# Float32r scores from stacked query and key parts in two small-attention layers

## The chip, the cores and the metric

The kernel runs on one core of a Trainium2 chip. The metric is the time of one execution in microseconds of the device (us); of several runs the median counts. Matrix products run on TensorE (PE, its weight loads as PEld), and VectorE (DVE), ScalarE (ACT) and GpSimd (POOL) work beside it; SP and ACT start most transfers.

## The reference, cut to what matters

Four blocks, each a cross-attention and a feed-forward part, act on `x` (4 sequences of 512 tokens, 128 wide) with a context of 77 rows for each sequence. The eight parts are numbered l = 0 to 7. Layers 4 and 6 are the two attentions of 16 heads with 8 numbers each:

```python
q = (x @ Wq.T).reshape(B, LQ, 16, 8).transpose(0, 2, 1, 3)     # layer 4: no bias
q, k = _rope(q), _rope(k)                                      # layer 4: x*cos + x_rot*sin
scores = jnp.einsum('bhqd,bhkd->bhqk', q, k)
probs = softmax(scores);  out = einsum('bhqk,bhkd->bhqd', probs, v) @ Wo.T
...
scores = einsum('bhqd,bhkd->bhqk', Q, K) * 8 ** -0.5           # layer 6: Q, K, V have a bias
scores = jnp.where(mask == 0, -1e9, scores)                    # and a mask
```

Layer 3 is a mixture of experts of which each token takes two; layer 5 is a network that couples each token with a mean over the sequence; layer 7 is a mixture over all experts.

## The kernel before, in words

The program handles the four sequences in two passes ("pairs") of two, s = 0 and 1; the second pass runs the same instructions about 695 us later. A function `schedule` writes one list of steps for a pair, and each engine walks that list in its order, taking from a table of its own the function of the step's name. So what two engines do in one step is bound by semaphores (`filled`, `free`, `rotated`, `heads_ready` and so on), and on one engine the order of the list is the order of execution.

`small_attention(l, between)` runs layers 4 and 6. A layer has 16 units k = 0 to 15, in the order of s, tile t of 128 queries, and half hf of the heads: a unit is 128 queries by eight heads by 77 keys, so 616 scores. In step k stand: `scores(k)` (PE), `less_max(k)` (DVE: maximum, line 1604, and subtraction, 1608), `exp(k-1)` (ACT), `turn_heads` or `project_tile` of an older tile, `mix_values(k-3)` (PE: ten records with 72 columns, `arenaD,arenaB`), and `turn_probs(k-2)` (PE: five transposes, `w_first,probs`; ACT: two copies into `arenaB`, line 1173). `between` adds other work at given k. Step k = 8 of layer 4 is different: there `between` comes after the transposes of unit 6 and ahead of `scores(8)`.

The scores (lines 869 to 881) multiply queries of all 16 heads, 128 rows = 16 heads x 8, with a block matrix `kbd[s]` in which each head's keys have their own 77 columns and zeros in the other heads' rows; one unit takes two float32 matmuls of 308 columns, each of which the trace shows as two records. Layer 6 adds two matmuls of type float32r (names `barred,ident_r`) that bring the mask. The rotated queries and the keys lie in `qh` (s = 0) and `kh` (s = 1).

`project_context(l, s)` makes keys and values: PE (about line 1091) multiplies the context, DVE (1841 to 1858) rotates the keys or adds their bias and copies the values, POOL (1427 to 1432) multiplies the keys by the 16-column `block` into `kbd[s]` and marks `heads_ready`. `project_queries(l, s)` (DVE 1860 to 1874) takes the queries from PSUM: three operations in layer 4 (cosine, sine, sum; mark `rotated`), one in layer 6. In layer 4 the queries of s = 0 come in step m = 33 of layer 3's list of rows, ahead of the last copies of layer 3's outputs (`row_out`, line 1821), which ACT sends to memory (`outs_dram`); eight gathers on POOL (line 1461) bring them back, and DVE's `combine` (line 1826) adds them in step k = 6 of layer 4. In layer 6 context and queries of s = 0 come at n = 20 of layer 5's list (`cycle` steps) and those of s = 1 in step k = 6.

## Time and profile before

| | |
|---|---|
| median of 3 runs | 1418.81 us (1414.2 to 1424.22) |
| profiled execution, span | 1422.1 us |
| PE busy | 1311.4 us, 92% |
| PEld busy | 1082.2 us, 76% |
| DVE busy | 759.2 us, 53% |
| ACT busy | 704.6 us, 50% |
| POOL busy | 205.3 us, 14% |
| chain that ended last, by engine | PE 75%, DVE 11%, ACT 5%, POOL 3% |

The span is that of one execution taken by the profiler, 0.2% over the median of the runs. Busy shares are means over the whole; a matmul's end is modelled, and a row "x10" joins ten instructions of a kind. In the chain each piece is followed back to what released it.

### The profile page before, as it was taken

What the parts mean: (1) busy time and instruction counts of PE and PEld (TensorE: products, weight loads), DVE (VectorE), ACT (ScalarE), POOL (GpSimd) and SP (SyncE); (2) the same over time, 40 slices, a digit from 0 to 9 for tenths busy, and PEclk for the clock granted to TensorE, in tenths of its full rate; (3) what the DMA queues carried; (4) which work ended last, traced back from release to release, by engine and by line L of the source; (5) the groups of instructions that cost most, each with busy time, mean ns of one, the idle gap of its engine ahead of it and who ended that gap; (6) DMA issues with size and microseconds to landing.
All of it is one profiled execution on the core that took longest, in us unless ns stands there. A gap on an engine that the chain in (4) does not pass through costs nothing.

```text
span 1422.1 us, 23276 instructions
## 1 busy us (share of the span) xinstructions
PE 1311.4 (92%) x8544; PEld 1082.2 (76%) x8544; DVE 759.2 (53%) x2099; ACT 704.6 (50%) x1486; POOL 205.3 (14%) x195
## 2 busy tenths in 40 slices
PE   6898899999988988999988989999999989899998
PEld 4696577778986766879966866777788967587898
DVE  6575544565417647744257825545643366576532
ACT  4563455555534354445457535555554335545453
POOL 1054100002142001000012610000203220010000
PEclk9899999999999899999999999999999979999999
DMA  7000000004483100000000000000228530000000
GB/s 275 1 1 1 1 1 1 1 1 162 119 291 108 57 1 0 6 1 16 1 16 1 1 1 1 1 1 1 73 90 270 165 139 0 1 1 2 0 9 8
DMA packets 30381, 64.87 MB, mean 46 GB/s; under 512 B 3358, under 2 KB 19008, under 8 KB 29504
## 3 DMA queue, kind: packets, MB, share of 16 engines
q1 hardware_dynamic: 15728, 49.56, 10.0%
q10 hardware_dynamic: 12496, 9.62, 2.1%
q0 software_dynamic: 2048, 4.20, 0.9%
q8 instruction: 72, 1.18, 0.3%
q14 instruction: 37, 0.30, 0.1%
HBM read 54.33 MB, written 9.04 MB: 45 GB/s over the span
## 4 chain that ended last, share of the span: by engine, by line
PE 75%; DVE 11%; ACT 5%; POOL 3%; issue 3%; DMA 3%; SPq 0%; DVEq 0%; POOLq 0%; ACTq 0%
PE psum L773 65%; PE psum L814 10%; DVE xn L1540 1%; ACT arenaB L1173 1%; POOL rows_dram L1453 1%; POOL arenaA L1461 1%; DMA arenaA<-rows_dram 1%; POOL rs L1415 1%; ACT arenaA L1173 1%; DMA rows_dram<-xn,row_at 1%; DVE arenaA L1891 1%; DVE nmax L1604 1%; DVE arenaC L1592 1%; DVE x L1826 1%; ACT probs L1173 1%
## 5 line engine op out<-in xcount | busy, mean ns | idle before, releaser
L1173 ACT ACTIVATE arenaB<-psum 128x512 f32<-128x512 f32 x448 | 167.9, 426 | 102.7 <-PE psum L814 101.3
L1173 ACT ACTIVATE arenaA<-psum,vec 128x512 f32<-128x512 f32 (+1 forms) x208 | 125.6, 614 | 157.9 <-PE psum L773 157.2
L773 PE MATMUL psum<-arenaD,arenaB 128*128 128x128 f32 (+2 forms) x1440 | 188.6, 280 | 7.3 <-ACT arenaB L1173 7.3
L773 PE MATMUL psum<-moe,arenaA 128*128 128x128 f32 x1504 | 187.5, 280 | 3.3 <-DVE gt L1713 1.6
L773 PEld LDWEIGHTS psum<-moe,arenaA 128*128 128x128 f32 x1504 | 181.1, 196 | 8.4 <-issue 3.8
L1173 ACT ACTIVATE probs<-probs,nmax 128x589 f32<-128x589 f32 x128 | 100.8, 788 | 173.6 <-DVEq L1687 173.5
L773 PEld LDWEIGHTS psum<-arenaD,arenaB 128*128 128x128 f32 (+1 forms) x1440 | 175.3, 195 | 12.8 <-ACT arenaB L1173 11.7
L1684 DVE CUSTOM_DVE_ANT_0 probs<-psum,shift 128x589 f32<-128x589 f32 x128 | 98.7, 771 | 150.5 <-PE psum L773 148.9
L814 PE MATMUL psum<-w_first,probs 128*128 128x128 f32 (+2 forms) x1120 | 161.8, 276 | 4.4 <-POOL probs L1479 2.5
L773 PE MATMUL psum<-seen,qh 128*128 128x512 f32 (+1 forms) x512 | 154.4, 423 | 0.0
L1415 POOL TENSOR_TENSOR rs<-ve,half_power 128x4 f32<-128x4 f32 x36 | 37.4, 1039 | 809.4 <-DVE ve L1522 805.6
L814 PEld LDWEIGHTS psum<-w_first,probs 128*128 128x128 f32 (+2 forms) x1120 | 132.5, 145 | 24.7 <-issue 19.0
L773 PEld LDWEIGHTS psum<-seen,qh 128*128 128x128 f32 x512 | 87.8, 191 | 64.2 <-issue 64.2
L1173 ACT ACTIVATE probs<-probs 128x616 f32<-128x616 f32 x96 | 68.8, 717 | 61.8 <-DVE probs L1608 53.1
L1173 ACT ACTIVATE arenaA<-psum 128x512 f32<-128x512 f32 (+2 forms) x130 | 57.2, 448 | 81.6 <-PE psum L773 40.8
L1661 DVE SCALAR_TENSOR_TENSOR x<-psum,gt,x 128x128 f32<-128x128 f32 x128 | 36.0, 344 | 110.7 <-PE psum L773 110.7
L773 PEld LDWEIGHTS psum<-arenaA,arenaB 128*128 128x128 f32 (+1 forms) x640 | 78.1, 192 | 9.7 <-issue 9.2
L773 PE MATMUL psum<-arenaA,arenaB 128*128 128x128 f32 (+1 forms) x640 | 83.7, 278 | 0.0
L773 PE MATMUL psum<-parts 128*128 128x512 f32 x336 | 83.4, 398 | 0.0
L1604 DVE TENSOR_REDUCE nmax<-psum 128x8 f32<-128x616 f32 x80 | 63.7, 796 | 35.1 <-PE psum L773 35.1
L1695 DVE TENSOR_SCALAR probs<-probs,rsum 128x589 f32<-128x589 f32 x128 | 68.1, 532 | 4.5
L773 PEld LDWEIGHTS psum<-parts 128*128 128x128 f32 x336 | 61.2, 188 | 11.7
(230 smaller groups left out, 1998.5 us busy)
## 6 DMA issues: line engine op xcount, KB each, us to landing
moe<-in_w_moe_dram SPq DMA_DIRECT2D x60, 512.0 KB, 5.4
moe<-in_w_moe_dram SPq DMA_DIRECT2D x2, 4096.0 KB, 12.8
moe<-in_w_folds_dram SPq DMA_DIRECT2D x3, 1024.0 KB, 11.2
outs_dram<-arenaC ACTq DMA_DIRECT2D x8, 384.0 KB, 5.5
rows_dram<-arenaB SPq DMA_DIRECT2D x2, 960.0 KB, 13.7
arenaA<-rows_dram SPq DMA_DIRECT2D x2, 768.0 KB, 5.4
arenaA<-rows_dram ACTq DMA_DIRECT2D x2, 768.0 KB, 9.9
w_l<-in_w_l_dram ACTq DMA_DIRECT2D x1, 1500.0 KB, 14.1
```

Of the source, the lines that this page charges most:

```text
L773: return nc.tensor.matmul(out, lhsT, rhs, start=start, stop=stop, skip_group_check=shared)
L814: return nc.tensor.transpose(out, in_, ident[0:p, 0:p])
L1173: return nc.scalar.activation(out, in_, func, **kw)
L1415: nc.gpsimd.tensor_tensor(rs[:, s, int(again), :], ve[:, s, int(again), :], half_power[:, 0:NT], ALU.pow)\
L1453: nc.gpsimd.indirect_dma_start(dram[f"rows{s}"], bass.IndirectOffsetOnAxis(ap=row_at[:, s, n:n + 1], axis=0), xn[:, s, n % NT, :], None).t ...
L1461: nc.gpsimd.indirect_dma_start(back[s][:, 128 * n:128 * n + 128], None, dram[f"outs{s}"], bass.IndirectOffsetOnAxis(ap=row_at[:, s, n:n + ...
L1540: last = v.tensor_scalar(xn[:, s, t, :], x[:, s, t, :], mv[:, s, t, 0:1], rs[:, s, r, t:t + 1], ALU.subtract, ALU.mult)
L1592: v.tensor_tensor(qn[0:p, n % 2, :].rearrange("p (h d) -> p h d", h=16), slot(i, 1024, p).rearrange("p (h d) -> p h d", h=16), hn[0:p, 2 + ...
L1604: v.tensor_reduce(nmax[:, k % 4, :], sc, AX, ALU.max, negate=True).then_inc(*unit_max.mark(l, s, hf, t))
L1661: last = v.scalar_tensor_tensor(x[:, s, t, :], slot(i, 128, at=128 * t), gt[:, s, 7, E * t + e:E * t + e + 1], x[:, s, t, :], ALU.mult, AL ...
L1684: v.tensor_tensor_reduce(row_probs[k % 4], slot(i, 589), shift1[:, s, t, h:h + 1].broadcast_to([128, 589]), 1.0, 3.0e38, ALU.add, ALU.min, ...
L1695: v.tensor_scalar(row_probs[k % 4], row_probs[k % 4], rsum[:, k % 4, 1, 0:1], None, ALU.mult)\
```

## The change

Query and key are each written as a rounded float32r value and the rest. The rounded queries of eight heads (64 rows) stay in their rows, and the rest goes to the other 64 rows, so one `query_parts[:, s, hf, :]` of 128 rows holds both for one half of the heads. Keys are projected with doubled weights (`halves`), so that each row half holds the same eight heads; they too are split, and POOL multiplies both parts by an 8-column `block` into `key_stack[s]` (128 x 2464 instead of 128 x 1232). A unit takes four float32r matmuls of 308 columns: two parts of the keys for each four heads, summed in PSUM. New are the step `stack_queries` (ACT: two copies of 64 x 512; DVE: two subtractions) directly after each `project_queries`, and on DVE a cast and a subtraction of the keys. `project_context(6, 0)` moves from n = 20 to n = 18. Buffers change place: the keys' parts share the memory of `arenaD`, the mask lies in `probs`, the values in `probs` and a new `values_b`. The loads of `w_l` grow from 3000 to 3248 and from 520 to 648 columns.

```diff
-               31: (lambda: norm_turn(4, 0),), 33: (lambda: do("project_queries", 4, 0, turn(), turn()),)}
+               31: (lambda: norm_turn(4, 0),), 33: (lambda: do("project_queries", 4, 0, turn(), turn()), lambda: do("stack_queries", 4, 0))}
...
-                        8: (lambda: norm_turn(4, 1), lambda: do("project_queries", 4, 1, turn(), turn())),
+                        8: (lambda: norm_turn(4, 1), lambda: do("project_queries", 4, 1, turn(), turn()), lambda: do("stack_queries", 4, 1)),
...
+        if n == 18:
+            do("project_context", 6, 0, gen(), big())
         if n == 20:
-            do("project_context", 6, 0, gen(), big())
             do("project_queries", 6, 0, turn(), turn())
+            do("stack_queries", 6, 0)
...
-                        6: (lambda: do("project_context", 6, 1, gen(), big()), lambda: do("project_queries", 6, 1, gen(), turn())),
+                        6: (lambda: do("project_context", 6, 1, gen(), big()), lambda: do("project_queries", 6, 1, gen(), turn()), lambda: do("stack_queries", 6, 1)),
```

On PE, in `scores`:

```diff
-                    pe.wait_ge(*(rotated.at(l, s) if l == 4 else reader_did("q", l, s)))
+                    pe.wait_ge(*low_part.at("q", l, s))
                     pe.wait_ge(*heads_ready.at(l, s))
...
                     for r in range(2):
-                        h = 4 * (2 * hf + r)
-                        last = mm(slot(i, 4 * KEYS, at=512 * r), rot[s][:, 0, t * 128:(t + 1) * 128],
-                                  kbd[s][:, h:h + 4, :].rearrange("p j k -> p (j k)"), stop=l == 4, shared=l == 6)
+                        for part in range(2):
+                            a = (4 * part + 2 * hf + r) * 4 * KEYS
+                            last = mm(slot(i, 4 * KEYS, at=512 * r), query_parts[:, s, hf, t * 128:(t + 1) * 128],
+                                      key_stack[s][:, a:a + 4 * KEYS], start=part == 0, stop=part == 1 and l == 4, shared=l == 6)
```

On ACT, the new step:

```diff
+            def stack_queries(l, s):
+                act.wait_ge(*rotated.at(l, s))
+                for half in range(2):
+                    rows_of = slice(64 * half, 64 * half + 64)
+                    last = f(query_parts[rows_of, s, half, :], query_temp[l, s][rows_of, 0, :], ACT.Copy)
+                last.then_inc(*high_part.mark("q", l, s))
```

On POOL, in `project_context`:

```diff
-                pool.wait_ge(*reader_did("kv", l, s))
-                nc.gpsimd.tensor_tensor(kbd[s], rot[s][:, 1, 0:KEYS].unsqueeze(1).broadcast_to([128, 16, KEYS]),
-                                        W["block"].unsqueeze(2).broadcast_to([128, 16, KEYS]), ALU.mult)\
+                pool.wait_ge(*keys_split.at(l, s))
+                nc.gpsimd.tensor_tensor(key_stack[s].rearrange("p (n h k) -> p n h k", n=4, h=8),
+                                        key_temp[1].unsqueeze(2).broadcast_to([128, 4, 8, KEYS]),
+                                        W["block"].unsqueeze(1).unsqueeze(3).broadcast_to([128, 4, 8, KEYS]), ALU.mult)\
```

On DVE, in `project_context`:

```diff
+                if (l, s) != (4, 0):
+                    dve.wait_ge(*heads_ready.at(*((l, 0) if s else (4, 1))))
+                link(v.tensor_copy(high.bitcast(F32R), kk))
+                v.tensor_tensor(low.bitcast(F32R), kk, high, ALU.subtract).then_inc(*keys_split.mark(l, s))
```

On DVE, the new step:

```diff
+            def stack_queries(l, s):
+                dve.wait_ge(*high_part.at("q", l, s))
+                for half in range(2):
+                    of, to = slice(64 * half, 64 * half + 64), slice(64 - 64 * half, 128 - 64 * half)
+                    last = v.tensor_tensor(query_parts[to, s, half, :], query_temp[l, s][of, 0, :],
+                                           query_parts[of, s, half, :].bitcast(F32), ALU.subtract)
+                last.then_inc(*low_part.mark("q", l, s))
```

On DVE at the end of layer 3's rows, where the queries of layer 4's first sequence are rotated (`psum,w_l`), the order before is, up to the first unit's maximum:

```order
L1864 TENSOR_TENSOR qh<-psum,w_l 128x512
L1868 TENSOR_TENSOR qh<-psum,w_l 128x512
L1870 TENSOR_TENSOR qh<-qh 128x512
L1821 COPY arenaC<-psum 128x128
L1604 TENSOR_REDUCE nmax<-psum 128x8
L1608 TENSOR_TENSOR probs<-psum,nmax 128x616
```

and of the change, where line numbers are those of the changed file and `arenaC` holds the unsplit queries:

```order
L1892 TENSOR_TENSOR arenaC<-psum,w_l 128x512
L1894 TENSOR_TENSOR arenaC<-psum,w_l 128x512
L1896 TENSOR_TENSOR arenaC<-arenaC 128x512
L1907 TENSOR_TENSOR query_parts<-arenaC,query_parts 64x512 x2
L1839 COPY arenaC<-psum 128x128
L1622 TENSOR_REDUCE nmax<-psum 128x8
L1626 TENSOR_TENSOR probs<-psum,nmax 128x616
```

Two subtractions now stand between the sum of the rotation and the copy `arenaC<-psum 128x128`, whose result ACT sends to `outs_dram`.

On PE at the head of layer 6 (`ctx_pad` and `ctx_again` are the context, `seen` and then `kh` or `qkh` the normed tokens) before:

```order
L773 MATMUL psum<-arenaA,w_l 128x256 x4
L814 MATMUL psum<-w_first,xn 128x128 x4
L773 MATMUL psum<-arenaA,w_l 128x256 x2
L773 MATMUL psum<-ctx_pad,w_l 128x77
L773 MATMUL psum<-w_l,ctx_again 128x128 x5
L773 MATMUL psum<-seen,w_l 128x512
L773 MATMUL psum<-kh,w_l 128x512
L773 MATMUL psum<-arenaD,qh 128x308 x2
```

and of the change:

```order
L782 MATMUL psum<-arenaA,w_l 128x256 x2
L782 MATMUL psum<-ctx_pad,w_l 128x77 x2
L782 MATMUL psum<-w_l,ctx_again 128x128 x5
L782 MATMUL psum<-arenaA,w_l 128x256 x2
L823 MATMUL psum<-w_first,xn 128x128 x4
L782 MATMUL psum<-arenaA,w_l 128x256 x2
L782 MATMUL psum<-seen,w_l 128x512
L782 MATMUL psum<-qkh,w_l 128x512
L782 MATMUL psum<-key_parts,query_parts 128x308 x4
```

The products of the context moved in front of the last products of layer 5's cycle, and a unit's scores became four instructions.

On DVE in step k = 6 of layer 6 (`psum,vec` adds a bias: keys 128x77, queries 128x512) before:

```order
L1850 TENSOR_SCALAR kh<-psum,vec 128x77
L1853 TENSOR_TENSOR arenaD<-psum,w_first 128x5x64 x2
L1872 TENSOR_SCALAR kh<-psum,vec 128x512
L1604 TENSOR_REDUCE nmax<-psum 128x8
L1608 TENSOR_TENSOR probs<-psum,nmax 128x616
```

and of the change:

```order
L1872 TENSOR_SCALAR probs<-psum,vec 128x77 x2
L1877 CAST probs<-probs 128x154
L1878 TENSOR_TENSOR probs<-probs 128x154
L1881 TENSOR_TENSOR values_b<-psum,w_first 128x5x64 x2
L1898 TENSOR_SCALAR arenaA<-psum,vec 128x512
L1907 TENSOR_TENSOR query_parts<-arenaA,query_parts 64x512 x2
L1622 TENSOR_REDUCE nmax<-psum 128x8
L1626 TENSOR_TENSOR probs<-psum,nmax 128x616
```

Between the queries' bias and the next maximum stand two subtractions that wait for ACT's copies; ahead of the values stand a cast and a subtraction of the keys.

## Rows read from the trace of the kernel before

**Rows 1.** The page: the chain that ended last, share of the span by engine.

```profile
PE 75%; DVE 11%; ACT 5%; POOL 3%; issue 3%; DMA 3%; SPq 0%; DVEq 0%; POOLq 0%; ACTq 0%
```

**Rows 2.** Timeline, layer 4: start us, us, engine, line, operation, out<-in, count, [idle <-releaser].

```profile
484.52 1.19 PEld L773 LDWEIGHTS psum<-arenaD,arenaB 128*128 128x128 f32 x10
...
486.24 1.20 PE L773 MATMUL psum<-arenaD,kh 128*128 128x308 f32 x4
486.33 0.76 ACT L1173 ACTIVATE arenaB<-psum 128x512 f32<-128x512 f32 x2 [1.35 <-PE psum L814]
...
487.28 0.38 PE L773 MATMUL psum<-w_l,arenaC 128*128 128x128 f32 x2
487.39 1.20 PEld L773 LDWEIGHTS psum<-arenaD,arenaB 128*128 128x128 f32 x10
```

**Rows 3.** Timeline, first half of layer 4, weight loads.

```profile
449.46 1.22 PEld L773 LDWEIGHTS psum<-arenaD,arenaB 128*128 128x128 f32 x10 [0.19 <-ACT arenaB L1173]
```

**Rows 4.** Timeline, layer 6, matmuls.

```profile
585.55 1.20 PE L773 MATMUL psum<-arenaD,kh 128*128 128x308 f32 x4
...
586.86 0.27 PE L814 MATMUL psum<-w_first,xn 128*128 128x128 f32 x1
...
591.75 1.20 PE L773 MATMUL psum<-arenaD,kh 128*128 128x308 f32 x4
```

**Rows 5.** Chain of waits, layer 4 from 436: start us, us, what.

```profile
441.04 2.04 DMA outs_dram<-arenaC
...
455.46 1.15 DVE x L1826 x4
```

**Rows 6.** Timelines, layer 4, s = 1, both pairs.

```profile
476.56 2.34 PE L773 MATMUL psum<-arenaD,kh 128*128 128x308 f32 x8 [1.51 <-DVE kh L1870]
...
496.80 0.79 DVE L1604 TENSOR_REDUCE nmax<-psum 128x8 f32<-128x616 f32 x1
...
1171.68 4.05 PE L773 MATMUL psum<-arenaD,kh 128*128 128x308 f32 x8 [1.51 <-DVE kh L1870]
...
1193.62 0.79 DVE L1604 TENSOR_REDUCE nmax<-psum 128x8 f32<-128x616 f32 x1
```

**Rows 7.** Layer 7: timeline; a tile's group, ns min/median/max, first and last start.

```profile
619.16 1.14 ACT L1173 ACTIVATE parts<-moe 128x512 fp32r<-128x512 f32 x2
...
L1765 DVE TENSOR_TENSOR parts<-seen,parts x4: 691/692/693, 619.5 to 1330.0; 128x512 fp32r<-128x512 f32 x4
```

**Rows 8.** Timeline, head of layer 6.

```profile
546.62 1.27 POOL L1444 TENSOR_TENSOR x<-x,gbias 128x512 f32<-128x512 f32 x1 [1.23 <-DVE xn L1540]
...
548.11 0.41 PEld L773 LDWEIGHTS psum<-ctx_pad,w_l 128*128 128x128 f32 x2
...
549.55 0.30 PEld L773 LDWEIGHTS psum<-seen,w_l 128*128 128x128 f32 x2
...
550.72 0.75 DVE L1872 TENSOR_SCALAR qh<-psum,vec 128x512 f32<-128x512 f32 x1
```

**Rows 9.** Timeline, behind layer 4's projection of the context.

```profile
401.72 2.26 POOL L1430 TENSOR_TENSOR arenaD<-kh,w_l 128x1232 f32<-128x1232 f32 x1 [0.25 <-DVE kh L1848]
...
405.36 0.69 PE L814 MATMUL psum<-w_first,arenaA 128*128 128x128 f32 x2 [3.39 <-DMA arenaA<-rows_dram]
...
410.49 1.03 POOL L1461 DMA_INDIRECT arenaA<-outs_dram,row_at  x1 [6.50 <-DMA outs_dram<-arenaC]
```

**Rows 10.** Timeline, layer 6, k = 6, DVE.

```profile
570.17 0.75 DVE L1872 TENSOR_SCALAR kh<-psum,vec 128x512 f32<-128x512 f32 x1
...
571.48 0.80 DVE L1604 TENSOR_REDUCE nmax<-psum 128x8 f32<-128x616 f32 x1 [0.56 <-PE psum L773]
```

**Rows 11.** The page: DMA issues, KB each, median us to landing.

```profile
w_l<-in_w_l_dram ACTq DMA_DIRECT2D x1, 1500.0 KB, 14.1
```

**Rows 12.** Windows: us, busy (count) of five engines, PEclk, DMA share, GB/s.

```profile
462.00:476.50 14.50, 12.15 (x41) 8.84 (x41) 6.02 (x15) 3.00 (x7) 0.00 (x0) 0.54 0.34 145
1161.00:1175.20 14.20, 11.79 (x31) 7.57 (x31) 4.18 (x9) 2.29 (x6) 0.00 (x0) 0.50 0.10 40
```

More of the change, by code:

```diff
@@ L49 @@
         ("bq1", 8), ("bk1", 8), ("bv1", 8), ("vb3", 1), ("br3", 8), ("cb1", 1), ("cb2", 1), ("cb3", 1), ("cb4", 1), ("gb1", 1),
-        ("gb2", 1), ("gb3", 1), ("ar", 1), ("qb3", 1), ("kb3", 1), ("b1_3", 32), ("g", 8), ("steps", 4), ("places", 16)]
+        ("gb2", 1), ("gb3", 1), ("ar", 1), ("qb3", 1), ("kb3", 2), ("b1_3", 32), ("g", 8), ("steps", 4), ("places", 16)]
 ROWS = [("b2_3", 128)]
@@ L447, in signal @@
             return signals[name]
+        F32R = mybir.dt.float32r
         W = {}
@@ L473, in program @@
         eps = sb("eps", [128, 1])
-        mask = sb("mask", [128, NT * KEYS], I32)
         barred = sb("barred", [128, NT, 4 * KEYS], mybir.dt.float32r)
@@ L500, in program @@
         arenaB = sb("arenaB", [128, 5 * L])
-        arenaD = sb("arenaD", [128, 5120])
+        with nc.sbuf_tensor("arenaD", [128, 5120], F32) as arenaD:
+            pass
+        key_parts = sb("key_parts", [128, 5120], mybir.dt.float32r)
+        values_b = sb("values_b", [128, 720])
         probs = sb("probs", [128, 4464])
+        mask = probs[:, 3696:3696 + NT * KEYS].bitcast(I32)
         nmax = sb("nmax", [128, 4, 8])
         rsum = sb("rsum", [128, 4, 2, 8])
-        qh = sb("qh", [128, 2, L])
-        kh = sb("kh", [128, 2, L])
+        with nc.sbuf_tensor("qkh", [128, 4 * L], F32) as qkh:
+            pass
+        query_parts = sb("query_parts", [128, 2, 2, L], mybir.dt.float32r)
+        qh, kh = [qkh[:, 2 * L * n:2 * L * n + 2 * L].rearrange("p (i q) -> p i q", i=2) for n in range(2)]
         cross1 = sb("cross1", [128, H1, 128])
@@ L519, in program @@
             pass
-        parts_all = sb("parts", [128, 8 * L], mybir.dt.float32r)
+        parts_all = sb("parts", [128, 8 * L], F32R)
         psum = ctx.enter_context(nc.psum_tensor("psum", [128, 8 * 512], F32))
@@ L537, in program @@
         kbd0 = [a.rearrange("p (m r k) -> p m r k", m=8, r=2) for a in kbd0_flat]
-        kbd = [arenaD[:, 1280 * s:1280 * s + 16 * KEYS].rearrange("p (h k) -> p h k", h=16) for s in range(NS)]
-        vsum = [arenaD[:, 2560 + 720 * s:3280 + 720 * s].rearrange("p (c g n) -> p c g n", c=CHUNKS, g=2)
-                for s in range(NS)]
+        key_stack = [key_parts[:, 2464 * s:2464 * s + 2464] for s in range(NS)]
+        key_temp = [probs[:, a:a + 4 * KEYS].rearrange("p (n k) -> p n k", n=4) for a in (3184, 3492)]
+        query_temp = {(l, s): (arenaC[:, 0:1024] if (l, s) == (4, 0) else arenaA[:, 4096:5120]).rearrange("p (i q) -> p i q", i=2)
+                      for l in (4, 6) for s in range(NS)}
+        vsum = [a.rearrange("p (c g n) -> p c g n", c=CHUNKS, g=2) for a in (probs[:, 2464:3184], values_b[:, :])]
         cmp = probs[:, 3696:3696 + 3 * NT * E * E].rearrange("p (n c) -> p n c", n=3)
@@ L548, in program @@
         hid_after = arenaC[:, 0:4 * L].rearrange("p (f q) -> p f q", f=FT)
-        F32R = mybir.dt.float32r
         def parts_at(a):
@@ L633, in program @@
         heads_ready = signal("heads_ready")
+        keys_split = signal("keys_split")
         mean_ready = signal("mean_ready")
@@ L1095, in project_context @@
                 take(i)
-                last = mm(slot(i, KEYS), W[wk], cT)
-                if l == 4:
-                    last = mm(slot(i, KEYS, at=KEYS), W[wkr], cT)
+                for turned, w in enumerate((wk, wkr) if l == 4 else (wk,)):
+                    for half in range(2):
+                        last = mm(slot(i, KEYS, at=KEYS * (2 * turned + half)), W[w][:, 128 * half:128 * half + 128], cT)
                 last.then_inc(*filled[i].mark("kv", l, s))
@@ L1873, in project_queries @@
                         .then_inc(*free[j].mark("q", l, s))
+                    dve.wait_ge(*free[j].at("q", l, s))
+                    dve.sem_inc(*rotated.mark(l, s))
+            def stack_queries(l, s):
+                dve.wait_ge(*high_part.at("q", l, s))
+                for half in range(2):
+                    of, to = slice(64 * half, 64 * half + 64), slice(64 - 64 * half, 128 - 64 * half)
+                    last = v.tensor_tensor(query_parts[to, s, half, :], query_temp[l, s][of, 0, :],
+                                           query_parts[of, s, half, :].bitcast(F32), ALU.subtract)
+                last.then_inc(*low_part.mark("q", l, s))
             def global_net(s, part, i):
@@ L1905, in _ @@
                          places=places, row_out=row_out, combine=combine,
-                         project_context=project_context, project_queries=project_queries,
+                         project_context=project_context, project_queries=project_queries, stack_queries=stack_queries,
                          global_net=global_net, couple=couple)
```

46 lines of the change are left out of this document (26 added, 20 removed).

## The prediction

> **What bounds the kernel now.** I read the page first, for the chain that ended last: three quarters of the span lie on PE, 11% on DVE, 5% on ACT [rows 1]. So work taken from PE can count, but a chain over a whole span doesn't say what a step of two layers is worth. For that I read the timeline of a few steps in both layers, then the chain of waits through layer 4, and last the stretches around the four places at which `stack_queries` is put in.
>
> In a steady step of layer 4 PE runs nearly without a gap, and the two float32 matmuls of a unit take 486.24 to 487.28, so 1.04 us [rows 2]. Beside PE there is a loop through ACT. The weight loads of one unit's mixing begin at 484.52, behind them PE transposes the next unit's probabilities, ACT copies these (from 486.33, 0.76), and the next mixing reads the copies: 1.81 + 0.76, and some 0.05 for the signal, is 2.62 us. The scores are not in that loop. The step as it stands is 487.39 - 484.52 = 2.87 us [rows 2]. So PE's order holds the step now, and the loop is only 0.25 us behind. At one place in the first half of the layer the loads of the mixing already wait for that copy, 0.19 us [rows 3]. In layer 6 the mask makes the unit longer: scores and mask take 585.55 to 586.86, 1.31 us, and two steps take 591.75 - 585.55 = 6.20, so 3.10 each [rows 4].
>
> In layer 4's first half neither holds the end. The chain goes from the rotated queries over the copy of the last rows and its transfer (441.04) to eight gathers on POOL and to `combine` at 455.46 [rows 5].
>
> **The gain of a unit.** The two float32r mask matmuls have the shape of the new ones, 128 rows and 308 columns: 1.31 - 1.04 = 0.27, so 0.135 each. Four take 0.54 instead of 1.04, and a unit saves 0.50 us. Over 64 units (two pairs, two layers, 16 each) that is 32 us if all of it lay on the path. The rows say how much does.
>
> Layer 4, units 0 to 7: the step waits for the gathers [rows 5], which the scores don't move. Gain 0.
>
> Layer 4, units 8 to 15: `scores(8)` and `scores(9)` stand one behind the other, eight records, and `scores(8)` begins at 476.56; the maximum of the last unit begins at 496.80 [rows 6]. The first two units save 1.0 together. The six steps behind them fall from 2.87 to the loop's 2.62, 0.25 each, 1.5. Gain 2.5 of the 20.24 us.
>
> Layer 6: units 0 to 5 are accompanied by DVE's work on the second sequence's norm and layer 5's end, which I take as the bound there: gain 0 (if PE were the bound, 5 x 0.45, 2.3 us a pair; that is in the range). From k = 7 to 14, seven steps fall from 3.10 to 2.65, which is just over the loop's 2.62: 7 x 0.45 = 3.1.
>
> **The price of stacking.** Ahead of the first scores that need them, two copies on ACT and then two subtractions on DVE, each waiting for the other engine. Layer 7 has the same operations on 512 columns: two copies into float32r took 1.14 us, and a subtraction 0.692 [rows 7]. 1.14 + 2 x 0.69 + two signals of 0.04 is 2.6 us. These rows are of 128 partitions, the new operations of 64, for which I have no row. If half the partitions cost half the time it would be 1.3; if the crossing from one half to the other cost as much again as a subtraction, 4. I take 2.6, since the number of columns is equal. What is queued behind differs by place:
>
> - Layer 4, s = 0. On DVE the copy of the last output rows stands behind the subtractions. Its transfer leaves at 441.04 now, and all gathers and `combine` follow [rows 5]; `combine` waited 1.01 us for them. Everything moves by 2.6: **+2.6**.
> - Layer 4, s = 1. PE waited 1.51 us for the last rotation before `scores(8)` [rows 6], with nothing else to do there, as this step's order has its transposes ahead. **+2.6**, less the 2.5 gained above.
> - Layer 6, s = 0. DVE's bias begins at 550.72, and scores follow as soon as it is through. +2.6. Against it, `project_context` moves away: PE spent 548.11 to 549.55, 1.44 us, on it right in front of the queries [rows 8]. At n = 18 it stands in front of other products of layer 5, so between 0 and 1.44 comes back; I take 0.6. **+2.0**. POOL's multiplication is twice as large, 2 x 2.26 = 4.5 us [rows 9]; it can start when the work ahead of it on POOL ends, 546.62 + 1.27 = 547.9 [rows 8], and ends at 552.4. The stacked queries are ready at 550.72 + 0.75 + 2.6 - 0.6 = 553.5: hidden, by 1.1 us.
> - Layer 6, s = 1, k = 6. DVE itself is blocked for 2.6 between the bias at 570.17 and the next maximum at 571.48, before which it idled 0.56 [rows 10]. The keys' cast and subtraction add some 0.25. 2.6 - 0.56 + 0.25 = **+2.3**. Queued behind is `less_max(6)`, so the exponentials and all later units of the layer.
>
> Sum of a pair: 2.6 + 2.6 - 2.5 + 2.0 + 2.3 - 3.1 = 3.9. Two pairs: +7.8.
>
> **What I cost at nothing.** In layer 4's `project_context` PE has four more records of 77 columns, DVE a cast, a subtraction and a wait for POOL, POOL 2 x 4.5 us. PE then waits 3.39 us for rows from memory until 405.36, and POOL 6.50 us until its gathers at 410.49 [rows 9], so all of it is covered. Without this cover POOL's part alone would be 2.3 us for each s. The larger load of `w_l` grows from 3000 to 3248 columns, 124 KB; at the pace of the present one, 1500 KB in 14.1 us [rows 11], that is 1.2 us, and its weights are first needed long behind the start.
>
> **The clock.** While the second sequence's queries are made in layer 4, PE waits often, and its granted clock falls to the lower of its two levels, 1.2 GHz: 0.54 of full in pair 0 and 0.50 in pair 1 [rows 12]. In pair 0 it is back at 2.4 GHz when `scores(8)` begin: their eight records take 2.34 us. In pair 1 it isn't, they take 4.05, and from there to the last unit's maximum it is 1193.62 - 1171.68 = 21.94 us against 20.24 [rows 6]. So a late rise costs 1.7. The change makes PE wait 2.6 us longer ahead of `scores(8)`, 4.1 in all, with nothing to keep it awake. I expect the low level in both pairs: **+1.7**, once. Sum 7.8 + 1.7 = **+9.5 us**. The profiled execution would be 1431.6. The median of the runs before is 3.3 lower, 1418.81, and from there I predict **1428.3 us**.
>
> The Trainium skill ("TensorE: Matmul & The Clock Gate", Part 1: The HAM clock gate) says that PE's default is the throttled state and that activity releases it. By that rule each new wait on PE is a place for the low level, the waits in layer 6 too, which the first rival prices from rows. The trace agrees for layer 4, where the low level stands in both pairs, 0.54 and 0.50.
>
> **Rivals.**
>
> 1. *The low clock comes at more places.* At k = 6 of layer 6 PE has no scores to go on with while DVE is blocked, and waits some 3 us; at the head of layer 6 likewise. For it: pair 1 shows that a wait of 1.51 ahead of `scores(8)` was enough not to be back. Against: in layer 6 PE works on mixing and transposes up to the wait. Four more low stretches at 1.7 each: +6.8, about 1435.
> 2. *Stacking is hidden (faster).* If PE, ACT and DVE all found other work during the four stacks, the price would fall away: 2.6 + 2.6 + 2.0 + 2.3 = 9.5 a pair, so 3.9 - 9.5 = -5.6 a pair, -11.2 in all and no late clock: 1407.6. It is decided by the time between the end of the rotation (or bias) and the next 308-column matmul: if that stays near 0.1 us, this case holds. The orders speak against it: in each engine's list the consumer stands directly behind.
> 3. *POOL's multiplication is late.* With its new output in float32r and 2464 columns it might take more than 4.5 us, and `heads_ready` would come after the queries at both places of layer 6. From 1.1 us over the estimate on it decides; at twice, 9 us, the head of layer 6 starts 556.9 - 553.5 = 3.4 us later in each pair: about 1435. For it: nothing shows this form on POOL. Against: 2.26 us for 1232 columns leaves little to add but columns.
> 4. *The change doesn't do what it says on PE.* If a float32r matmul with fresh weights of 128 columns each took 0.26 instead of 0.135 (the mask's two share their weights), a unit would save nothing: 2 x (2.5 + 3.1) more, about 1440.
>
> **How the numbers follow.** The forecast has 0.56, the first rival 0.22, the second 0.10, the third and the fourth 0.06 each. The forecast's own range is 1420 to 1438, from the bounds of its costs: stacks of 1.3 us instead of 2.6 (four places, two pairs, -10.4, about 1418) or of 4 us (+11, about 1439), and layer 6's first units at most -4.6. Both lower bounds together would give 1413.3. The range for all is 1412 to 1440. It holds nearly all of the forecast (0.53), most of the first rival (0.20), the third (0.06) and half of the fourth (0.03), 0.82, and leaves out the second. A measurement of this kernel can tell about 1% from no change, 14 us. Slower than 1433 come 0.13 of the first rival, 0.03 of the third, 0.05 of the fourth and 0.09 of the forecast, 0.30; faster than 1404.6 about half of the second, 0.05.
>
> **What would show it.** Right: the four records of a unit take about 0.54 us; units 8 to 15 of layer 4 step at about 2.62, with the mixing's weight loads waiting for ACT; layer 6 from k = 7 on steps at about 2.65; two copies and two subtractions take about 2.6 us at each of the eight places, and the first scores follow directly; `combine` in layer 4 comes 2.6 later behind the last rows' copy; PE's clock is low at `scores(8)` in both pairs. Wrong: if the stacks take half or the scores start ahead of them; if steps fall below 2.6, so that ACT's loop wasn't the bound; if layer 6's first six steps get shorter; or if POOL's multiplication ends after the stacked queries.

## The result, and the profile after

The changed kernel took 1445.13 us (median of 4 runs, 1442.99 to 1450.47), the kernel before in runs beside it 1421.51 us; the ratio is 1.0173, interval 1.0127 to 1.0219. It is slower by more than a measurement's uncertainty, and 1445 lies outside the predicted range, 5 us above its end. The profiled execution has a span of 1445.2 us, 23.1 more than before.

The page of the changed kernel, busy times and chain (to read against [rows 1]):

```profile
PE 1299.2 (90%) x8568; PEld 1085.8 (75%) x8568; DVE 784.3 (54%) x2135; ACT 715.4 (50%) x1502; POOL 222.0 (15%) x195
...
PE 71%; DVE 14%; ACT 5%; POOL 4%; issue 3%; DMA 3%; SPq 0%; DVEq 0%; POOLq 0%; ACTq 0%
```

PE is busy for 12.2 us less, and DVE's share of the chain has grown from 11% to 14%. Where the time went is best seen at the maximum of each unit (one operation of DVE, in both kernels in the same order). The table shows how much later it starts than before, and what each stretch adds:

| up to the maximum of | forecast of the stretch | pair 0 | pair 1 |
|---|---|---|---|
| end of layer 0 | 0 | -2.4 | 13.1 (+0.1 from the end of pair 0) |
| last unit of layer 4 | +2.7, and 1.7 for the clock in pair 0 | 2.9 (+5.4) | 12.7 (-0.4) |
| unit 0 of layer 6 | +2.0 | 8.9 (+5.9) | 18.9 (+6.2) |
| unit 9 of layer 6 | +2.3 and the first gains | 14.6 (+5.8) | 24.7 (+5.8) |
| last unit of layer 6 | rest of -3.1 | 12.9 (-1.7) | 23.1 (-1.7) |

The start of pair 0, 2.4 us earlier, lies ahead of all changed places; it goes with PE's low clock, which before lasted 10.2 us from 35.1 and 3.4 us more from 69.3, and here 6.8 us in all. This part is luck of the one execution. Layer 4 came out at +5.0 over both pairs, where 7.1 was forecast. All of the surplus is in layer 6: 12.1 instead of 4.0 at its head, and 11.6 against 4.6, less the gains, around k = 6.

First the units. Timeline of the changed kernel, layer 4, s = 1 (against [rows 2]):

```profile
484.77 0.81 PE L782 MATMUL psum<-key_parts,query_parts 128*128 128x308 f32 x4
...
485.41 0.38 PE L782 MATMUL psum<-w_l,arenaC 128*128 128x128 f32 x2
...
485.75 1.19 PEld L782 LDWEIGHTS psum<-probs,arenaB 128*128 128x128 f32 x10 [0.15 <-ACT arenaB L1183]
```

The four float32r records take 0.64 us, 0.40 less than the float32 pair. Now the weight loads of the mixing wait for ACT's copies; the units' maxima follow each other at 2.62 to 2.69 us in place of 2.88 to 2.91. In layer 6 the same view, two steps (against [rows 4]):

```profile
599.63 0.81 PE L782 MATMUL psum<-key_parts,query_parts 128*128 128x308 f32 x4
...
600.71 0.14 PEld L823 LDWEIGHTS psum<-w_first,xn 128*128 128x128 f32 x1 [0.24 <-DVE xn L1638]
...
605.22 0.83 PE L782 MATMUL psum<-key_parts,query_parts 128*128 128x308 f32 x4
```

Two steps take 5.59 us, so 2.80 each. In every second step PE stands in front of the transposes of a tile that DVE has not normalised yet.

The stack at layer 4, s = 0, timeline:

```profile
439.46 1.27 ACT L1183 ACTIVATE query_parts<-arenaC 64x512 fp32r<-64x512 f32 x2 [3.47 <-DVE arenaC L1896]
...
442.20 1.90 PE L782 MATMUL psum<-key_parts,query_parts 128*128 128x308 f32 x8 [3.34 <-DVE query_parts L1907]
```

From the end of the sum (439.43) to the first scores it is 2.77 us. The head of layer 6, timeline:

```profile
548.94 1.26 POOL L1462 TENSOR_TENSOR x<-x,gbias 128x512 f32<-128x512 f32 x1 [1.23 <-DVE xn L1558]
549.31 0.99 DVE L1877 CAST probs<-probs 128x154 fp32r<-128x154 f32 x1
...
550.57 0.88 DVE L1881 TENSOR_TENSOR probs<-psum,w_first 128x320 f32<-128x320 f32 x2
...
551.60 1.59 PE L782 MATMUL psum<-arenaA,w_l 128*128 128x256 f32 x4 [2.91 <-DVE probs L1881]
...
560.27 0.83 PE L782 MATMUL psum<-key_parts,query_parts 128*128 128x308 f32 x4 [2.76 <-DVE query_parts L1907]
```

Two waits, not one: 2.76 us for the stack, near the forecast 2.6, and 2.91 us behind the moved products of the context. Their values hold a PSUM slot that the next product of layer 5 needs, and DVE copies them late. Together they are 5.7 of the 5.9 us. And the cast took 0.99 us, where the three others of a pair took 0.24; it ends just behind POOL's operation (550.20). Now k = 6 of layer 6, timeline (against [rows 10]):

```profile
579.00 4.35 POOL L1447 TENSOR_TENSOR key_parts<-probs,w_l 128x2464 fp32r<-128x2464 f32 x1 [6.32 <-DVE probs L1878]
...
580.59 1.27 ACT L1183 ACTIVATE query_parts<-arenaA 64x512 fp32r<-64x512 f32 x2 [2.61 <-DVEq L1901]
...
581.89 2.71 DVE L1907 TENSOR_TENSOR query_parts<-arenaA,query_parts 64x512 fp32r<-64x512 f32 x2 [1.39 <-ACT query_parts L1183]
...
584.51 0.79 DVE L1622 TENSOR_REDUCE nmax<-psum 128x8 f32<-128x616 f32 x1
...
587.14 0.48 PE L823 MATMUL psum<-w_first,xn 128*128 128x128 f32 x1 [3.80 <-DVE xn L1638]
```

The two subtractions take 2.71 us, elsewhere 1.39. PE then waits 3.80 us in front of the transposes of a tile (`xn`) that DVE normalises only behind them, and its clock falls. Windows of the changed kernel (time, then busy and count of PE, PEld, DVE, ACT, POOL, then PEclk):

```profile
586.20:593.00 6.80, 5.86 (x27) 5.86 (x28) 3.38 (x9) 2.42 (x5) 0.00 (x0) 0.50 0.01 4
```

For 6.8 us PE runs at 1.2 GHz; from the maximum of unit 7 to that of unit 8 another 2.3 us are lost.

### The profile page after: what moved, and what is told of

It is laid out like the page before. It is cut to its first block, busy times and chain, and to the rows that moved or that the text cites. A ratio compares the mean times of both kernels' runs of the same rounds, so it can differ in the third digit from the quotient of the medians.

```text
span 1445.2 us, 23389 instructions
## 1 busy us (share of the span) xinstructions
PE 1299.2 (90%) x8568; PEld 1085.8 (75%) x8568; DVE 784.3 (54%) x2135; ACT 715.4 (50%) x1502; POOL 222.0 (15%) x195
## 4 chain that ended last, share of the span: by engine, by line
PE 71%; DVE 14%; ACT 5%; POOL 4%; issue 3%; DMA 3%; SPq 0%; DVEq 0%; POOLq 0%; ACTq 0%
PE psum L782 61%; PE psum L823 9%; DVE xn L1558 2%; DVE nmax L1622 1%; DVE probs L1626 1%; POOL rs L1432 1%; ACT arenaB L1183 1%; POOL rows_dram L1471 1%; POOL arenaA L1479 1%; DMA arenaA<-rows_dram 1%; DVE query_parts L1907 1%; ACT arenaA L1183 1%; DMA rows_dram<-xn,row_at 1%; DVE arenaA L1928 1%; ACT query_parts L1183 1%
## 5 line engine op out<-in xcount | busy, mean ns | idle before, releaser
L782 PE MATMUL psum<-seen,qkh 128*128 128x512 f32 (+1 forms) x512 | 154.4, 423 | 0.0
L823 PEld LDWEIGHTS psum<-w_first,probs 128*128 128x128 f32 (+2 forms) x1120 | 134.8, 147 | 24.4 <-issue 18.9
L782 PEld LDWEIGHTS psum<-seen,qkh 128*128 128x128 f32 x512 | 87.8, 191 | 64.2 <-issue 64.2
L782 PE MATMUL psum<-arenaD,arenaB 128*128 128x128 f32 (+1 forms) x800 | 103.3, 278 | 0.0
L782 PEld LDWEIGHTS psum<-arenaD,arenaB 128*128 128x128 f32 (+1 forms) x800 | 95.2, 192 | 0.0
L782 PE MATMUL psum<-key_parts,query_parts 128*128 128x308 f32 x256 | 59.0, 362 | 23.4 <-DVE query_parts L1907 20.7
## 6 DMA issues: line engine op xcount, KB each, us to landing
arenaA<-rows_dram ACTq DMA_DIRECT2D x2, 768.0 KB, 10.2
```

Of the source, the lines that this page charges most:

```text
L782: return nc.tensor.matmul(out, lhsT, rhs, start=start, stop=stop, skip_group_check=shared)
L823: return nc.tensor.transpose(out, in_, ident[0:p, 0:p])
```

## The experiments

Two theories stood after the trace. A: the stacks cost what they should, and the surplus is POOL, whose doubled multiplication holds up DVE, together with the moved context, whose values DVE frees late. B: the stacks themselves cost more, or the products lost their covers anywhere. All ratios are to the kernel before, run beside each; the changed kernel stands at 1.0173.

**e1_back20.** The context back at n = 20:

```diff
-        if n == 18:
+        if n == 20:
             do("project_context", 6, 0, gen(), big())
-        if n == 20:
             do("project_queries", 6, 0, turn(), turn())
```

> The one edit against the changed kernel: project_context(6, 0) stands at n = 20 again, ahead of the queries, as in the kernel before. Theory A (the move to n = 18 costs: there the values hold a PSUM slot that a product of layer 5's cycle needs next, and DVE frees it late, so PE idled 2.91 us): that idle time goes, 1.44 us of PE come back in front of the queries, and POOL's multiplication (4.33 us) then runs beside the subtractions. The head of layer 6 costs about 4 us a pair against the kernel before instead of 6, so about 2 us a pair and 4 to 5 us in all faster than the changed kernel, about 1440 and a ratio near 1.014. Rival B (the stack of the queries and POOL's multiplication hold the first scores, wherever the context stands): within 1 us of the changed kernel, ratio 1.017. Rival C (POOL's multiplication becomes the bound when it starts later): slower than the changed kernel by 2 us or more.

1443.04 us, ratio 1.0164 (1.0129 to 1.0199): not to be told apart from the changed kernel. The head of layer 6 still cost 5.7 and 4.6 us. PE's wait for the values went, and part of it came back in another:

```profile
555.69 4.33 POOL L1446 TENSOR_TENSOR key_parts<-probs,w_l 128x2464 fp32r<-128x2464 f32 x1 [1.95 <-DVE probs L1877]
...
558.57 2.69 DVE L1906 TENSOR_TENSOR query_parts<-arenaA,query_parts 64x512 fp32r<-64x512 f32 x2 [1.39 <-ACT query_parts L1182]
```

POOL ends at 560.02; the first subtraction lasts until 560.56 and the second takes 0.69. PE's wait for the stack grew by that from 2.76 to 4.07 us, so of the 2.91 us that went 1.31 came back. The other 1.6 are what the head gained in pair 1 (4.6 in place of 6.2). In pair 0 PE's clock was low from 520.7 to 527.5, where the changed kernel had no such stretch, and little was left. Theory A's wait is shown, its gain in the whole time is not.

**e2_ctx_early.** Layer 6's second context at k = 4 (in its `between`, the line moves from 6 to 4).

> The one edit against the changed kernel: in layer 6 project_context(6, 1) moves from step k = 6 to k = 4; queries and stack stay at k = 6. In the changed kernel the two subtractions of the stack took 2.71 us at k = 6, where POOL's multiplication of the keys ran from 579.00 to 583.35, and 1.39 us at the three other places, where POOL did nothing or something else. Theory A (DVE and POOL hinder each other): the subtractions at k = 6 take 1.39 us again, the stretch from the fifth to the sixth unit's maximum falls from 9.44 us by 1.3 plus DVE's work on the context that moved away (1.9), some of which returns at k = 4; a pair gains 1.3 to 3.6, the larger if PE's clock then stays up, in all 3 to 7 us, ratio about 1.013. Rival B (the subtractions are slow there for their own sake, by the form or by ACT's exponential beside them): they still take 2.7 us, and the total moves by less than 2 us.

1445.02 us, ratio 1.0188 (1.015 to 1.0226): no gain in all, so theory A's time missed. Its mechanism held: the subtractions at k = 6 took what they take elsewhere, in all 12 of this group:

```profile
L1907 DVE TENSOR_TENSOR query_parts<-arenaA,query_parts x12: 685/686/689, 476.6 to 1287.3; 64x512 fp32r<-64x512 f32 x12
```

From unit 5's to unit 6's maximum the loss fell from 4.0 to 0.9 and 1.0 us; units 4 and 5 lost 2.0 more, since DVE's work on the context now stood ahead of them, and the low clock stayed (2.3).

**e3_low_later.** The stack in two steps, DVE's part in k = 7:

```diff
+                        7: (lambda: do("stack_low", 6, 1),),
...
-            def stack_queries(l, s):
+            def stack_low(l, s):
                 dve.wait_ge(*high_part.at("q", l, s))
```

> The one edit against the changed kernel: at the second sequence of layer 6 the stack is cut in two steps; ACT's copies stay in k = 6, DVE's subtractions move to k = 7, behind the maximum of unit 6. Nothing is left out. Theory A (at k = 6 DVE stands blocked in front of the unit's maximum, first waiting 1.39 us for ACT, then 2.71 us in the subtractions; PE's mixing waits for that 3.80 us and its clock falls): the maximum of unit 6 comes some 4 us earlier, PE's wait of 3.80 us is split, and the low clock from 586.2 to 593.0 goes; a pair gains 3 to 5 us, in all 6 to 10 us, ratio about 1.012. Rival B (the subtractions are on the path wherever they stand, since scores(8) waits for them): gain at most the 1.39 us of waiting a pair, in all under 3 us, ratio 1.016.

1433.49 us, ratio 1.0111 (1.0075 to 1.0147). From unit 5 to unit 9 it lost nothing any more (-0.5 and -0.4, where the changed kernel had +5.5 and +5.6), so 12 us by the traces, above the upper end of theory A. By the whole times it is less sure: all four runs lie below all of the changed kernel's, by 11.6 us in the median, but the ratio fell by 0.62%, 9 us. Timeline of DVE:

```profile
580.36 0.80 DVE L1624 TENSOR_REDUCE nmax<-psum 128x8 f32<-128x616 f32 x1
...
582.98 1.39 DVE L1909 TENSOR_TENSOR query_parts<-arenaA,query_parts 64x512 fp32r<-64x512 f32 x2
```

The maximum no longer waits, and the subtractions begin 0.09 us ahead of POOL's end (583.07) and take 1.39. The clock stays high: 1.00 from 582 to 590. So about half of the 23.1 us of the traces, by the ratios a third, was the order of two steps on DVE at k = 6, with the hold by POOL and the low clock that came of it.

**e4_halves.** A signal for each half of the heads, on ACT, DVE and PE:

```diff
-                last.then_inc(*high_part.mark("q", l, s))
+                        .then_inc(*high_part.mark("q", l, s, half))
...
-                    pe.wait_ge(*low_part.at("q", l, s))
+                    pe.wait_ge(*low_part.at("q", l, s, hf))
```

> The one edit against the changed kernel: the stack's signals are given for each half of the heads, so DVE subtracts the first half while ACT copies the second, and the first unit waits for the first half alone. Nothing is left out. Theory A (the stack lies on the path with its whole length, 2.75 us at each place): the first scores follow the end of the rotation or bias by 0.64 + 0.70, 1.35 us, instead of 2.75; the second sequence of layer 4 and the head of layer 6 gain 1.4 each, k = 6 and the first sequence of layer 4 about 0.7 each; 4.2 a pair, 8 us in all, ratio about 1.011. Rival B (the stacks are hidden or something else is late next at these places, such as POOL's keys in layer 6 or the gathers in layer 4): 0 to 3 us in all, ratio 1.015 to 1.017.

1440.19 us, ratio 1.0145 (1.0111 to 1.0179); the medians are 5 us apart, the profiles 6.7, but the intervals overlap, and the ratio lies between the two theories. The trace decides the mechanism, place by place:

```profile
475.30 1.57 PE L782 MATMUL psum<-key_parts,query_parts 128*128 128x308 f32 x8 [2.89 <-DVE query_parts L1907]
```

In layer 4, s = 1, ACT starts at 473.90 and the first scores at 475.30, 1.40 instead of 2.74 us; there the stack lies on the path. At the head of layer 6 PE's wait for it fell from 2.76 to 1.43 us, but the next wait of PE, for work of layer 5 on DVE, grew from 1.50 to 2.21, so half of the gain was lost again, in the manner of rival B. At k = 6 nothing was gained (4.0 and 4.1 us from unit 5 to unit 6).

**f1_ctx13.** The context at n = 13 instead of 18.

> The one edit against the changed kernel: project_context(6, 0) stands at n = 13 of layer 5's list instead of n = 18, where neither the norm of layer 6 nor POOL's addition of the bias stands beside it. Theory A (at n = 18 DVE is late with the values: 1.11 us of norm, 0.5 of bias and a cast of 0.99 that ended with POOL's 1.26 us addition stand ahead of them, and PE waits 2.91 us for the PSUM slot; at n = 20 the later subtraction waits for POOL instead): the cast takes 0.24, PE's wait goes, and no POOL work lies beside the subtractions; the head of layer 6 costs 2.5 to 3 us a pair against the kernel before, not 6; in all 6 to 7 us faster than the changed kernel, about 1438, ratio 1.012. Rival B (any place in layer 5 costs as much, since its chain of products is tight): within 2 us of the changed kernel, ratio 1.016.

1448.63 us, ratio 1.021 (1.0173 to 1.0248). The expected gain of theory A failed, by choice of the place: the head of layer 6 cost 8.9 and 8.2 us. Timeline:

```profile
538.66 4.33 POOL L1447 TENSOR_TENSOR key_parts<-probs,w_l 128x2464 fp32r<-128x2464 f32 x1 [19.61 <-DVE probs L1878]
539.35 3.79 DVE L1926 TENSOR_SCALAR arenaA<-arenaA,scaled,gl 128x256 f32<-128x256 f32 x1
```

An operation of layer 5 that takes 0.41 us elsewhere took 3.79 us and ended 0.15 us behind POOL; PE waited 4.67 us for what follows it on DVE. So it is not the form of the subtraction. Nor is every operation held that has its operands in SBUF: in e3_low_later a statistic of `x` (`stat<-x`, at 582.29) took its usual 0.29 us while POOL multiplied.

**f2_all.** Halves, the cut at k = 6, n = 13, and in layer 4 the last rows' copy ahead of the subtractions.

> Three edits together against the changed kernel: the stack signals by halves; the subtractions of layer 6's second sequence in k = 7; project_context(6, 0) at n = 13. Besides, at layer 4's first sequence the subtractions stand behind the copy of the last rows. Nothing is left out. Theory A (these four places hold nearly all of the loss): 12 us from the cut at k = 6, some 5 from the halves, 7 from n = 13; 1445 - 24 = 1421, so within 0.5% of the kernel before, ratio 0.995 to 1.005, and faster only by what the units gain. Rival B (the gains overlap, as the same PE waits are counted twice, or the clock stays low at other places): no lower than 1432, ratio above 1.009.

1433.04 us, ratio 1.009 (1.0061 to 1.0119). Short of theory A, and rival B's number; the trace gives the reason, the 7.3 and 8.3 us that n = 13 costs at the head of layer 6.

**f3_two_matmuls** and **h1_half_pool.** Both leave out the products with the rest of the keys; in the second POOL doesn't make that rest either:

```diff
-                        for part in range(2):
+                        for part in range(1):
```

```diff
-                nc.gpsimd.tensor_tensor(key_stack[s].rearrange("p (n h k) -> p n h k", n=4, h=8),
-                                        key_temp[1].unsqueeze(2).broadcast_to([128, 4, 8, KEYS]),
+                nc.gpsimd.tensor_tensor(key_stack[s].rearrange("p (n h k) -> p n h k", n=4, h=8)[:, 0:2],
+                                        key_temp[1][:, 0:2].unsqueeze(2).broadcast_to([128, 2, 8, KEYS]),
```

> The one edit against the changed kernel: the matmuls with the rest of the keys are left out (so the scores lack that part); a unit takes two float32r matmuls instead of four, 0.29 us less of PE. Everything else, the stack too, stays. Theory A (in the steady steps the loop of mixing, transposes and ACT's copies holds layer 4 at 2.62 to 2.69, and in layer 6 every second step waits for DVE's normalised tile before its transposes): the steps stay as they are in layer 4 (2.65) and fall by at most 0.1 in layer 6's other steps; in all 0 to 3 us faster than the changed kernel, ratio 1.014 to 1.018. Rival B (PE's row of work still holds the steps): 0.29 less in each of some 14 steps a pair, 8 us in all, ratio 1.011.

> Against the kernel with two float32r matmuls a unit: POOL multiplies only the rounded keys, which are the only ones read there (128 x 1232 instead of 128 x 2464), so about 2.2 us instead of 4.33. The rest of the keys is left out as there. Theory A (a DVE operation with two operands in SBUF waits until POOL's multiplication ends): at k = 6 of layer 6 POOL ends some 0.7 us before the first subtraction begins, so both take 0.69 us, 1.39 together, not 2.71, in both pairs; the kernel is 1.3 us a pair faster than that one, up to 3.6 if PE's clock stays up, 1443 to 1448, ratio 1.016 to 1.020. Rival B (it isn't POOL: the form or ACT's exponential stretches the subtraction): 2.7 us as before, ratio 1.021.

The first took 1450.49 us, ratio 1.0209 (1.0172 to 1.0246), above what both theories expected. Half of PE's work for the scores taken away gained nothing in all. The steps of units 9 to 14 of layer 6 fell from 2.75 to 2.65 us on average, so the scores hardly hold them; what that gave was lost where PE's clock stayed low longer (last section). The second took 1447.36 us, 1.02 (1.0156 to 1.0244), which is not to be told apart from the first; but in its trace POOL takes 2.27 us, ends at 577.60, and the subtractions from 578.21 on take 1.38. From unit 5 to unit 6 it lost 2.8 us where the first lost 3.9 and 4.1, so POOL's hold is worth the 1.3 us a pair of theory A. In the whole kernel none was stretched:

```profile
L1907 DVE TENSOR_TENSOR query_parts<-arenaA,query_parts x12: 685/686/687, 475.2 to 1286.1; 64x512 fp32r<-64x512 f32 x12
```

**b1_move18.** The kernel before with nothing but the move of the context to n = 18.

> The kernel before with one part of the change alone: project_context(6, 0) moves from n = 20 to n = 18; no stacks, float32 scores. Theory A (the move costs by itself: the values hold a PSUM slot until DVE, busy with the norm, frees it): PE shows a wait for DVE's values behind the products of the context, 1 to 2.5 us, and 1.44 us come back ahead of the queries; the head of layer 6 changes by 0 to +1.5 us a pair, in all 0 to 3 us slower than the kernel before, ratio 1.000 to 1.002. Rival B (the move saves PE's 1.44 us, as the forecast took it): 1 to 3 us faster, ratio 0.998 to 0.999. Rival C (all of the loss at the head of layer 6 beyond the stack comes from the move, 3.5 us a pair): 7 us slower, ratio 1.005.

1423.41 us, ratio 1.0013 (0.9996 to 1.0031), so the whole time is not to be told apart from the kernel before. At the head of layer 6 it lost 2.5 and 0.5 us, and PE waited there, 1.55 us and in pair 1 1.54:

```profile
549.74 1.10 PE L774 MATMUL psum<-arenaA,w_l 128*128 128x256 f32 x4 [1.55 <-DVE arenaD L1854]
```

By the trace the move makes this wait by itself (in pair 1 a low-clock stretch that the kernel before has at 1240.0 was missing, which hid most of it). Beside the change the wait is 2.91 us; there the cast, which POOL holds, and the subtraction of the keys stand in front of the values. That these make the difference is read from the order on DVE, not tested.

**g3_f32_two.** Float32 again for the products, on the operands of the change (two matmuls, the rest of the keys left out).

> Against the changed kernel: the four float32r matmuls of a unit are replaced by two float32 matmuls on the same operands (so the rest of the keys is left out, as with the two float32r matmuls); stacks, splits and places stay. A unit takes 1.04 us of PE again instead of 0.58. This prices the use of float32r alone. Theory A (the steady steps gain 0.25 to 0.3 where PE held them, and the rest is hidden): steps of layer 4 at 2.87 again and of layer 6 at 3.05 to 3.16, so 5 to 8 us in all slower than the changed kernel, ratio 1.021 to 1.023. Rival B (a fuller PE keeps its clock up, and gives back what it costs): within 2 us of the changed kernel, ratio 1.016 to 1.019. Rival C (the full 0.46 of each unit is on the path): 29 us slower, ratio 1.037.

1458.36 us, ratio 1.0276 (1.0234 to 1.0317), 13 us over the changed kernel by medians and 10.1 in the profiles, more than theory A and far from rival C. The steps of units 10 to 15 are in both layers those of the kernel before, to 0.01 us. By the profiles float32r brings some 10 us, and everything around it costs 33. But the 10 are not all steps: 3.3 of them arose between the maxima of units 7 and 8 of layer 4 in pair 1 (0.8 in pair 0), where PE's clock was low from 1176.8 to 1197.3, 20.5 us, and in the changed kernel for 10.3.

**g1_ctx_layer4** and **g2_no_ctx_edit.** The edits of f2_all, with the context in layer 4's step k = 13, and at n = 18.

> As the kernel of all edits together (signals by halves, subtractions of layer 6's second sequence in k = 7, the last rows' copy ahead of the subtractions in layer 4), but with project_context(6, 0) in step k = 13 of layer 4. Nothing is left out. There DVE's operations read PSUM. Theory A (POOL's multiplication of 4.33 us holds up DVE's operations that read and write SBUF alone: a cast at n = 18, a product of layer 5's couple at n = 13, which took 3.79 us instead of 0.41, the subtractions at n = 20 and at k = 6): in layer 4 no operation of DVE is stretched; PE's and DVE's work there costs 1 to 2 us a pair, and the head of layer 6 costs only the shortened stack and some of the clock, 1 to 3 us a pair instead of 7.3 and 8.3. Some 4 us a pair less than with n = 13: about 1426, ratio 1.001 to 1.006. Rival B (the place costs as much anywhere): ratio 1.009 as there.

> The same edits, with project_context(6, 0) left at n = 18 as in the changed kernel. Nothing is left out. Theory A: head of layer 6 at 4 to 5 us a pair (the stack by halves, PE's wait for the values as before), so 3 us a pair better than n = 13 and worse by 2 than layer 4's k = 13: about 1427 to 1429, ratio 1.004 to 1.007. Rival B (all edits gain less together than singly): ratio 1.009 or more.

1428.26 us, ratio 1.0059 (1.0039 to 1.0079), and 1426.46 us, ratio 1.0043 (1.0017 to 1.0068); the two can't be told apart. The stretches that follow are of executions of 1420.4 and 1422.3 us. At k = 13 the head of layer 6 lost only 1.3 and 0.4 us, but units 10 to 15 of layer 4 lost 2.4 and 3.1. There theory A missed: an operation of DVE on 128x4 numbers in SBUF (`ve<-mv`) took 1.73 us instead of 0.17 and ended with POOL, and PE waited 1.93 us for DVE behind it. With n = 18 the head lost 4.0 and 4.4 (5.9 and 6.2 in the changed kernel). Not all of that gain is the signals by halves: PE's low clock lay ahead of the wait for the values, which was 1.60 and 1.53 us there. In the lower of the two about a quarter of the loss is left (0.43% of 1.73%), and both are still slower than the kernel before.

## Why the prediction was wrong

The direction of the sum was right, and it was too small: 9.5 us were forecast, 23.1 came in the profile. Over both pairs the head of layer 6 cost 8.1 us more than forecast, the stretch around k = 6 6.5 more, and layer 6's later units gave back 2.8 less; against that layer 4 cost 2.1 less than its terms, and the start came 2.4 early, by PE's clock. So the miss of the terms is larger than that of the sum.

- *The gain.* The unit saves 0.40, not 0.50 us. Layer 4's loop through ACT set the step at 2.62 to 2.69, as the prediction had it, and from unit 7 to unit 15 the changed kernel gained 2.6 us on the float32 experiment in pair 0, where 2.5 were forecast. The 2.65 for layer 6 missed: two steps average 2.80, because DVE's normalised tile comes late in every second one; from unit 9 on 1.7 a pair came back, where the seven steps from k = 7 had been put at 3.1. That the 11.2 us forecast in all stand so near the 10.1 of the float32 experiment is luck: the clock of pair 1 filled the gap.
- *The price of a stack.* 2.6 us were forecast and 2.74 to 2.77 measured, the 64 partitions costing as much as 128; a subtraction took 0.686 us. For layer 4, s = 0, `combine` came 2.5 and 2.6 us later behind the rotation, as forecast. That the stacks lie on the path is shown by the signals by halves for layer 4, s = 1, and in part for the head of layer 6.
- *The head of layer 6, +2.0.* This step failed: it cost 5.9 and 6.2. "Between 0 and 1.44 comes back; I take 0.6" counted PE's part of the moved step alone. Nothing came back, as PE worked without a gap from 543.39 to the first scores in the kernel before. The values of the moved step take a PSUM slot, and DVE frees it only behind the norm, the bias, the cast and the subtraction; PE waited 2.91 us. The sum had no term for the new wait. Left at n = 20, the stack's subtraction waited for POOL (e1_back20): the "hidden" multiplication was hidden from PE, not from DVE.
- *k = 6, +2.3.* This failed too: 5.5 and 5.6 us from unit 5 to unit 9. POOL held the first subtraction for 1.3 us, PE's transposes waited 3.80 us for DVE, and the low clock took 2.3. The first rival had named this place and mechanism of the clock and priced it at 1.7.
- *The clock, +1.7 in layer 4.* The low level stood at `scores(8)` in both pairs, as forecast. Its price is not separable: in pair 0 the low stretch lasted from 463 to 484, in pair 1 it was broken (1173.3 to 1180.1 and 1186.9 to 1190.4), and both pairs together came to 5.0 where the terms of layer 4 gave 7.1.
- *Costs at nothing.* They held for POOL's and PE's extra work in layer 4, where PE still waited 2.23 us for rows from memory; under that cover POOL held a sum of DVE on the keys for 2.71 us instead of 0.32. Of the third rival, POOL late, the trace shows the time (4.33 where 4.5 was taken) right and the consequence wrong: it wasn't the scores that waited for `heads_ready`.

The Trainium skill ("SBUF — State Buffer", SBUF: two separate sides) says that DVE and GpSimd share one pair of ports, taken as a lock for a whole instruction, by a DVE operation with two SBUF inputs among others (that one only against a GpSimd operation that reads SBUF), while the other side is blocked. By that rule the first subtraction at k = 6 would end behind POOL, and the traces agree: it ends at 583.91 and POOL at 583.35, in e1_back20 at 560.56 and 560.02. The prediction did not weigh this; by the 2.71 and 1.39 us measured it was worth 1.3 us a pair at k = 6.

## What to carry to other kernels

Before a step is moved, ask which buffer it takes and who frees it, not only how long its own instructions last: the products were 1.44 us, the wait for their slot 2.91. When a POOL operation is made longer, lay its span over DVE's operations whose operands all lie in SBUF: subtractions, a sum, a cast and products with scalars lasted until its end here, while copies from PSUM (0.88 us for two, as without POOL) and the statistics did not. And an operation that must wait for another engine belongs behind the work that others wait for: the same two subtractions one step later gave 12 of the 23 us of the traces.

## What was not expected of the hardware

Less work on PE made a stretch slower. Windows of layer 4's first half, 442.80 to 456.50, in the kernel before, the changed kernel and the one with two float32r matmuls a unit:

```profile
442.80:456.50 13.70, 12.92 (x87) 10.66 (x86) 10.84 (x22) 7.07 (x15) 7.70 (x8) 1.00 0.19 50
```

```profile
442.80:456.50 13.70, 12.66 (x79) 11.76 (x77) 10.60 (x18) 7.75 (x16) 7.70 (x8) 0.75 0.19 53
```

```profile
442.80:456.50 13.70, 11.78 (x51) 10.21 (x49) 9.48 (x16) 6.92 (x13) 7.70 (x8) 0.50 0.18 53
```

The granted clock, a mean over stretches at 1.2 and at 2.4 GHz, was 1.00, 0.75 and 0.50 of full. From unit 0's to unit 5's maximum the three kernels took 10.24, 10.77 and 12.77 us in pair 0, and 10.24, 11.23 and 12.77 in pair 1. (The counts of records in a window fall in part because PE is slower; a unit has four records in the first two kernels and two in the third.) Before, PE had waited 0.62 us for the rotation ahead of this stretch. In the other two it waited 3.34 us for the stack, so between these two only the matmuls differ: 2.0 and 1.5 us more were lost with less work. g3_f32_two, with the same wait of 3.34 us and the longer float32 matmuls, stood at 0.88 and 0.89 in windows as long, and took 10.75 and 10.76 us. It is not the matmuls alone: h1_half_pool has two of them a unit as well, and stood at 0.70 in pair 0 (10.94 us) and at 0.54 in pair 1 (12.77). The whole times of the changed kernel and of f3_two_matmuls (ratios 1.0173 and 1.0209) can't be told apart.
